# Output experts of three tiles made between the projections of later tiles

**Profile.** The page is one execution under the profiler, slowest core; times in us unless marked ns, Lnnn a source line. Parts: engine busy times, 40 slices in busy tenths (PEclk is TensorE's granted clock), DMA queues, the critical chain, the costliest instruction groups (busy, mean ns, idle before and its releaser), DMA issues.

```text
span 289.2 us, 4153 instructions
## 1 busy us (share of the span) xinstructions
PE 245.9 (85%) x1260; PEld 176.4 (61%) x1260; DVE 219.4 (76%) x572; ACT 157.6 (54%) x400; POOL 165.1 (57%) x213
## 2 busy tenths in 40 slices
PE   1568799998899777879897897989999999998990
PEld 0535476555456356665645875867877877776780
DVE  6688566889954879773758859788888889889894
ACT  4044667655647534874507422756665676666780
POOL 5543067874493342159330180887677577765896
PEclk9995779999999999999999977999999999999997
DMA  6599400000000000000000000000000000000000
GB/s 199 106 267 291 102 5 0 0 0 2 0 1 2 0 0 0 3 0 0 3 0 0 2 0 0 2 0 1 0 5 0 0 2 0 1 0 18 12 21 25
DMA packets 16182, 7.75 MB, mean 27 GB/s; under 512 B 3041, under 2 KB 16033, under 8 KB 16161
## 3 DMA queue, kind: packets, MB, share of 16 engines
q1 hardware_dynamic: 14737, 6.40, 8.9%
q10 hardware_dynamic: 1424, 1.10, 1.2%
HBM read 6.97 MB, written 0.52 MB: 26 GB/s over the span
## 4 chain that ended last, share of the span: by engine, by line
PE 50%; DVE 26%; POOL 10%; ACT 7%; issue 4%; DMA 2%; SPq 1%; POOLq 0%; DVEq 0%; ACTq 0%
PE PS L1186 7%; PE PS L1185 7%; PE PS L1184 7%; PE PS L752 6%; PE PS L836 3%; PE PS L869 3%; PE PS L883 3%; POOL ACP L469 2%; POOL PT L407 2%; ACT P L660 2%; DVE ACO L1643 2%; DVE mx L1337 2%; DMA rows_b<-in_L_xattn_bv 2%; POOL PO L479 2%; ACT YS L718 2%
## 5 line engine op out<-in xcount | busy, mean ns | idle before, releaser
L469 POOL TENSOR_TENSOR ACP<-ACP,YS 128x384 f32<-128x384 f32 x48 | 48.8, 1017 | 15.4 <-ACT YS L718 12.8
L718 ACT ACTIVATE YS<-PS,RW 128x384 f32<-128x384 f32 (+2 forms) x96 | 39.9, 473 | 26.6 <-PE PS L1186 21.5
L1640 DVE SCALAR_TENSOR_TENSOR ACD<-PS,RW,ACD 128x128 f32<-128x128 f32 (+2 forms) x88 | 41.4, 471 | 4.0 <-PE PS L1186 1.5
L1184 PE MATMUL PS<-WEh,XTh 128*128 128x512 f32 x96 | 42.0, 437 | 1.8 <-ACT YS L718 1.8
L407 POOL TENSOR_SCALAR PT<-PT 128x512 f32<-128x512 f32 x40 | 24.8, 620 | 26.6 <-ACT PT L557 24.5
L1186 PE MATMUL PS<-WEh,XTl 128*128 128x512 f32 x96 | 38.6, 402 | 0.0
L1185 PE MATMUL PS<-WEl,XTh 128*128 128x512 f32 x96 | 38.5, 401 | 0.0
L1337 DVE TENSOR_REDUCE mx<-PS 128x4 f32<-128x616 f32 x32 | 24.6, 793 | 11.2 <-PE PS L836 10.9
L557 ACT ACTIVATE PT<-PS 128x512 f32<-128x512 f32 x40 | 22.5, 597 | 9.8 <-PE PS L869 8.9
L1184 PEld LDWEIGHTS PS<-WEh,XTh 128*128 128x128 f32 x96 | 18.7, 195 | 6.1 <-ACT YS L718 2.2
L421 POOL TENSOR_TENSOR WEl<-WE,WEh 128x384 fp32r<-128x384 f32 x16 | 15.7, 1005 | 11.6 <-ACT WEh L582 8.3
(11 more groups left out here) (291 smaller groups left out, 571.4 us busy)
## 6 DMA issues: line engine op xcount, KB each, us to landing
WE<-in_L_ffn_q_proj SPq DMA_DIRECT2D x4, 256.0 KB, 4.8
WE<-in_L_ffn_k_proj SPq DMA_DIRECT2D x4, 256.0 KB, 4.9
WE<-in_L_ffn_v_proj SPq DMA_DIRECT2D x4, 256.0 KB, 5.1
OE<-in_L_ffn_o_proj SPq DMA_DIRECT2D x4, 256.0 KB, 4.7
X<-in_x SPq DMA_DIRECT2D x2, 256.0 KB, 3.1
WL<-in_L_xattn_W_f ACTq DMA_DIRECT2D x1, 512.0 KB, 4.9
out<-X SPq DMA_DIRECT2D x8, 64.0 KB, 1.5
WL<-in_L_xattn_W_f ACTq DMA_DIRECT2D x1, 256.0 KB, 4.9
```

The costliest lines, as they stand in the source:

```text
L469: added = pool.tensor_tensor(acc, first, part(e), ALU.add)
L718: last = act.activation(YS[:, slot, base + off:base + off + z - a], bank(2 + n % RING, z - a, off), ACT.Copy, scale=w[:, t, e:e + 1])
L1184: pe.matmul(bank(k), xh, wh, start=True, stop=False)
L1640: ins = v.scalar_tensor_tensor(acc, src, w, acc, ALU.mult, ALU.add)
```

**Old kernel.**

| | before |
|---|---|
| median of 3 runs | 290.49 us |
| the profiled execution | 290.94 us, its span 289.2 us |
| granted TensorE clock, mean | 0.958 |
| busy TensorE matmul | 245.9 us (85%) |
| busy VectorE | 219.4 us (76%) |
| busy ScalarE | 157.6 us (54%) |
| busy GpSimd | 165.1 us (57%) |
| chain that ended last | PE 50%, DVE 26%, POOL 10%, ACT 7% |

**Reference program.**

```python
# b=2, t=512 here; 16 experts; x_n is the layer-normed x
rw = gating(x_n)                                          # (b, t, 16)
q = einsum('btc,ech,bte->bth', x_n, q_proj, rw)           # k, v the same way
scores = where(causal, einsum('bqh,bkh->bqk', q, k) * scale, -inf)
ao = einsum('bqk,bkh->bqh', softmax(scores), v)
out = einsum('bth,ehc,bte->btc', ao, o_proj, rw)
x = x + out
```

**Modification.** The list of products gets a new order: tiles 0 to 4 are projected, then come the outputs of tile 0, projections of 5, outputs of 1, projections of 6, outputs of 2, projections of 7, and outputs of 3 to 7. The output products that ScalarE copies go to a buffer of their own, YO, with a semaphore of its own; GpSimd adds up in the new order. For the last tile each causal step but the first stands two products closer to the tile's projections, so that its last one (AOl) still precedes its outputs. The work itself is the same.

```diff
--- before.py
+++ after.py
@@ -82,18 +82,24 @@
         CHUNK = 512
         QKV = 3 * C
         PER_TILE = E * QKV // CHUNK
-        FIRST_OUT = NT * PER_TILE
-        NPROD = FIRST_OUT + NT * E * C // CHUNK
+        PER_OUT = E * C // CHUNK
+        NPROD = NT * (PER_TILE + PER_OUT)
+        tiles = [(False, 0), (False, 1), (False, 2), (False, 3), (False, 4), (True, 0), (False, 5), (True, 1), (False, 6), (True, 2), (False, 7)]
+        tiles += [(True, t) for t in range(3, NT)]
+        start = {}
+        where = []
+        for final, t in tiles:
+            start[final, t] = len(where)
+            where += [(final, t, c) for c in range(PER_OUT if final else PER_TILE)]
         RING = 6
 
         def product_of(n):
 
-            if n < FIRST_OUT:
-                t, c = divmod(n, PER_TILE)
-                pair, r = divmod(c, 6)
-                return t, 2 * pair + r % 2, r // 2
-            t, quad = divmod(n - FIRST_OUT, E * C // CHUNK)
-            return t, quad, None
+            final, t, c = where[n]
+            if final:
+                return t, c, None
+            pair, r = divmod(c, 6)
+            return t, 2 * pair + r % 2, r // 2
 
         def segments(n):
 
@@ -121,8 +127,11 @@
 
         def attention_at(n, offset):
 
-            t, rest = divmod(n - offset, PER_TILE)
-            return t - 1 if rest == 0 and 0 <= t - 1 < NT else None
+            for t in range(NT):
+                step = offset - 2 if t == NT - 1 and offset > 5 else offset
+                if n == start[False, t] + PER_TILE + step:
+                    return t
+            return None
 
         stack_bank = [6, 7, 4, 5]
         HB = 6
@@ -267,6 +276,7 @@
         AOh = sb("AOh", [R, NT * R], F32R)
         AOl = sb("AOl", [R, NT * R], F32R)
         YS = sb("YS", [R, 2, 4 * QKV])
+        YO = sb("YO", [R, 2, 2 * CHUNK])
         ACP = sb("ACP", [R, 2, QKV])
         ACD = sb("ACD", [R, 2, QKV])
         QKVN = sb("QKVN", [R, NT, QKV])
@@ -453,7 +463,8 @@
                 pool.wait_ge(S("xhi"), b + 1)
                 pool.tensor_tensor(XTl[:, sl], XNT[:, sl], XTh[:, sl].bitcast(F32), ALU.subtract).then_inc(S("xlo"), 1)
 
-            for t in range(NT):
+            def project_sum(t):
+
                 acc = ACP[:, t % 2, :]
                 for pair in range(2):
                     def part(e):
@@ -462,7 +473,7 @@
                         if pair == 0 and e == 0:
                             continue
 
-                        pool.wait_ge(S("y_act"), 6 * t + 3 * pair + ((e + 1) * QKV - 1) // CHUNK + 1)
+                        pool.wait_ge(S("y_act"), taken(start[False, t] + 6 * pair + 2 * (((e + 1) * QKV - 1) // CHUNK)))
                         if pair == 0 and e == 1 and t >= 2:
                             pool.wait_ge(S("qkvn"), t - 1)
                         first = part(0) if pair == 0 and e == 1 else acc
@@ -472,16 +483,24 @@
                             pool.wait_ge(S("y_sum"), 2 * t + pair + 1)
                         else:
                             link(added)
-            for t in range(NT):
+
+            def out_sum(t):
+
                 po = PO[:, t % 2, :]
-                first = FIRST_OUT + 4 * t
+                first = start[True, t]
                 pool.wait_ge(S("y_act"), taken(max(n for n in range(first, first + 4) if on_scalar(n))))
-                pool.tensor_tensor(po, YS[:, t % 2, 0:CHUNK], YS[:, t % 2, CHUNK:2 * CHUNK], ALU.add).then_inc(S("y_sum"), 1)
-                pool.wait_ge(S("y_sum"), 2 * NT + t + 1)
+                pool.tensor_tensor(po, YO[:, t % 2, 0:CHUNK], YO[:, t % 2, CHUNK:2 * CHUNK], ALU.add).then_inc(S("o_sum"), 1)
+                pool.wait_ge(S("o_sum"), t + 1)
                 link(pool.tensor_tensor(po[:, 0:2 * C], po[:, 0:2 * C], po[:, 2 * C:4 * C], ALU.add))
                 link(pool.tensor_tensor(po[:, 0:C], po[:, 0:C], po[:, C:2 * C], ALU.add))
                 pool.wait_ge(S("y_dve"), taken(first + 3))
                 pool.tensor_tensor(X[:, t, :], ACO[:, t % 2, :], po[:, 0:C], ALU.add).then_inc(S("out_ready"), 1)
+
+            for final, t in tiles:
+                if final:
+                    out_sum(t)
+                else:
+                    project_sum(t)
 
 
         @block.scalar
@@ -705,17 +724,17 @@
                 if n == 0:
                     act.wait_ge(S("rw"), 1)
                 if c is not None:
-                    slot, w, base = g // 2, RW, c * CHUNK
+                    ys, w, base = YS[:, g // 2, :], RW, c * CHUNK
                     if c == 0 and t:
-                        act.wait_ge(S("y_sum"), 2 * t + slot - 1)
+                        act.wait_ge(S("y_sum"), 2 * t + g // 2 - 1)
                 else:
                     order = g if t == NT - 1 else g // 2
-                    slot, w, base = t % 2, RWO, order * CHUNK
+                    ys, w, base = YO[:, t % 2, :], RWO, order * CHUNK
                     act.wait_ge(S("rwo"), t + 1)
-                    if g == 0:
-                        act.wait_ge(S("y_sum"), 2 * NT + t - 1)
+                    if g == 0 and t >= 2:
+                        act.wait_ge(S("o_sum"), t - 1)
                 for e, a, z, off in segments(n):
-                    last = act.activation(YS[:, slot, base + off:base + off + z - a], bank(2 + n % RING, z - a, off), ACT.Copy,
+                    last = act.activation(ys[:, base + off:base + off + z - a], bank(2 + n % RING, z - a, off), ACT.Copy,
                                           scale=w[:, t, e:e + 1])
                 last.then_inc(S("y_act"), 1)
 
@@ -1172,7 +1191,7 @@
                     xh, xl, wh, wl = XTh[:, tile], XTl[:, tile], WEhf[:, cols], WElf[:, cols]
                     if t == 0:
                         pe.wait_ge(S("w_lo"), ((j + 1) * CHUNK - 1) // QKV + 1)
-                    if n % (TB * PER_TILE) == 0:
+                    if n == start[False, t] and t % TB == 0:
                         pe.wait_ge(S("xlo"), t // TB + 1)
                 else:
                     xh, xl = AOh[:, tile], AOl[:, tile]
@@ -1626,7 +1645,7 @@
 
                 t, g, c = product_of(n)
                 v.wait_ge(S("product"), n + 1)
-                first = 4 * t + FIRST_OUT + (2 if t == NT - 1 else 1)
+                first = start[True, t] + (2 if t == NT - 1 else 1)
                 if n == first and t >= 2:
                     v.wait_ge(S("out_ready"), t - 1)
                 parts = segments(n)
```

**After the run.** Run time went up by 0.76%.

The changed kernel took 292.50 us (median of 6 runs, 291.83 to 293.53) against 290.33 us before on the same chip: a ratio of 1.0076, 95% interval 1.0054 to 1.0099. It is slower by 0.76%, some 2.2 us. The profiled execution took 292.66 us, with a span of 290.9 us.

The account below looks back on a forecast made before the run. TensorE was taken as the limit while the projections run. Waits of 4.3 against 1.4 us end it 2.9 us later, then 3.3 us instead of 4.8 follow: net +1.4, 291.8 us, range 290.0 to 293.2.

Parts of the forecast that it names:

- Outputs among the projections cost nothing on TensorE but their own time: Output products put among the projections cost TensorE 8.4 us there, fit on the other engines; the tail loses the same 8.4.
- The wait for AOl of 2.2 us: Ahead of the last tile's output, TensorE waits for four steps (1.55) and AOl (0.29), some 2.2 us with hand-overs.
- The earlier waits of the tail: In the new tail: 0.8 us of wait for QKVN, 0.4 and 0.9 for copies of the turned queries and PCT.
- The work of TensorE is unchanged, so only its waits and what follows its end can change the time: For TensorE's whole work: waits of 4.3 us against 1.4, so TensorE ends 2.9 us later.
- Behind TensorE's end only the last sums remain, as GpSimd has caught up: From TensorE's end to GpSimd's last add: about 3.3 us instead of 4.8.
- The way in which the time would not rise: In the tail, VectorE hands on early causal steps without waits, only AOl's 2.2 us stay: 289.8 us; faster 0.18, within 0.2% 0.17.

**Why the prediction was right in direction and short in size.**

The kernel became slower by 2.2 us, where 1.4 was forecast (291.8 us; 292.5 measured, inside the range). **The main cause is the place of one small step.** With three tiles' outputs moved away, only 20 products (of three matmuls each) are left behind the last projection. AOl, the low part of the last tile's attention result, which that tile's output needs, is made on VectorE directly behind the weighted sum of the product just ahead of that output. TensorE stood idle for 2.2 us waiting for it, and then ran nine matmuls at a granted clock of 0.54 instead of 1.00. When the last tile's output was fed from the tile before it, so that nothing had to be waited for, the kernel took 0.9979 of the time before (0.9951 to 1.0006), and the stretch from the first add of the projections to the last add of the outputs fell by 2.95 us, more than the 2.65 us that the change had added. When AOl was only made ahead of that sum, this stretch fell by 2.24 us.

- **Outputs among the projections cost nothing on TensorE but their own time: right.** TensorE was busy 74.66 of 74.97 us there, and a kernel with two tiles moved and the old distances took 0.9998 of the time before.
- **The wait for AOl of 2.2 us: right**, as four steps of the weighted sum (1.55 us) and AOl itself (0.29) told beforehand: 2.22 us measured. Making AOl ahead of that sum cut it to 1.19 us.
- **The earlier waits of the tail: over-sized.** Expected were 0.8 us before the turn of the queries, 0.4 behind the copy of the turned queries and 0.9 behind the copy of the turned softmax; TensorE stood idle for 0.86, 0.12 and 0.12. A wait of 0.3 us among the projections was not in the sum. With the time that each wait costs beyond its idle time (0.17 us), all waits together grew by 2.9 us, as forecast, but as a balance of these misses.
- **"The work of TensorE is unchanged, so only its waits and what follows its end can change the time": this is the step that failed.** The work was the same, but not its pace. Behind the wait a matmul took 0.43 us instead of 0.23, 1.5 us in all that the sum didn't hold. TensorE's end came 4.5 us later, not 2.9. With the same wait filled with matmuls that nobody reads, the granted clock stayed at 1.00, the last products ran at full pace, and the end came 1.27 us earlier (1.0040 of the time before, against 1.0076).
- **Behind TensorE's end only the last sums remain, as GpSimd has caught up: right.** From TensorE's last matmul to GpSimd's last add it took 4.8 us before and 3.0 after (3.3 expected).
- **The way in which the time would not rise** (VectorE, relieved of three tiles, hands on the early steps without a wait, and only AOl costs) came half true: TensorE's early idle time shrank to 1.1 us, but the clock took more than that back.

That the time lies inside the range in spite of the missing 1.5 us is owed to the range's width (up to 293.2 us) and to an end 0.3 us shorter than forecast; the clock was not foreseen.

The granted clock fell to about half, so to the lower of its two levels (1.2 and 2.4 GHz), when TensorE began again after 2.2 us without work, and it was back at 1.00 3.7 us later, after TensorE had worked without a gap; both in two traces of the changed kernel (0.54 and 0.53). After waits of 1.3 us (before), 1.19 and 0.86 us (two of the variants) it stayed at 1.00. On this the Trainium skill, "TensorE: Matmul & The Clock Gate", section "What's actually happening", says: "the default state is throttled, and activity releases the throttle." The traces agree: an idle stretch brought the low clock, work in the same stretch kept the full one. The same page, section "Wait — 56ns, not 53.3ns?", gives 426.7 ns from start to start for 512 columns at the lower level; here the second to the ninth of the nine matmuls started 0.43 us apart.

**What to carry to other kernels.**

When independent work is moved out from between a chain of dependent steps, count what is left to hide the chain behind: here 32 products became 20, and the end of the chain met its consumer. Look at what stands ahead of the last steps of such a chain on their own engines; a result that another engine waits for goes ahead of work that nobody waits for yet. Here that order cost 1.0 us of the wait on VectorE, and ScalarE has AOh, the high part, behind a copy in the same way, which no run moved. And a wait of TensorE can be charged twice, once as the wait and once as a lower clock behind it, as here with 2.2 and 1.5 us; a sum over matmuls then has to be taken at the clock that follows the wait.

**What was unexpected of the hardware.**

The low clock hit behind a single idle stretch of 2.2 us after some 100 us of nearly gapless work at 1.00, and it cost 1.5 us of TensorE time. Nine small matmuls on an unused bank (2.17 us) were enough to prevent it. Yet in the second trace of the changed kernel TensorE had stood idle for almost as long, 1.97 us, at the start of the projections, and the granted clock stayed at 1.00 behind it:

```profile
179.25 0.50 PE L1203 MATMUL PS<-WEh,XTh 128*128 128x512 f32 x1 [1.97 <-ACT YS L737]
...
179.25:185.00 5.75, 5.75 (x25) 4.71 (x26) 4.90 (x11) 4.41 (x12) 4.68 (x5) 1.00 0.01 3
```

So these runs don't show which waits bring the low clock, only that this one did in both traces.

The part of the kernel ahead of the projections, the same in all seven traces, ended between 178.38 and 181.09 us: a spread as large as the effect under study, so that a stretch from a common mark tells more than the span.
